# Projection matmuls of an attention phase: spread evenly over the steps, or eight ahead of each pair's first weighing

## What was changed

Both fills of a pair become one sequence of 16 matmuls, and each step takes two of them, after the step's score matmuls and ahead of its waits and its weighing. Steps 0 to 7 thus have two each and step 8 none; with one fill in a pair, steps 0 to 3 have two each. Before, the first fill ran whole in step 0, ahead of the wait for `av_evac`, and the second gave one matmul at the end of each of steps 1 to 8.

```diff
-            before, spread = pair_fills(*divmod(p, 8))
-            beside = iter(()) if spread is None else fill(spread)
+            beside = chain.from_iterable(fill(n) for n in pair_fills(*divmod(p, 8)) if n is not None)
             for k in range(9):
                 n = 9 * p + k
                 if n + 2 < NSTEP:
                     scores(n + 2)
+                next(beside, None)
+                next(beside, None)
                 if k == 0:
-                    if before is not None:
-                        for _ in fill(before):
-                            pass
                     if p >= 1:
                         pe.wait_ge(av_evac, 2 * p)
                     pe.wait_ge(e_done, n + 1)
                     weigh(p, 0)
                 elif k >= 2:
                     pe.wait_ge(e_done, n + 1)
                     inst = weigh(p, k - 1)
                     if k == 8:
                         inst.then_inc(av_ps, 1)
                     if k == 2:
                         weigh_band(p)
-                if k >= 1:
-                    next(beside, None)
```

More of the change, by code:

```diff
@@ L6 @@
 from contextlib import ExitStack
+from itertools import chain
 F32 = mybir.dt.float32
```

## The computation

```python
xn = layernorm(x)                       # x: 8 x 4096 x 1024
q, k, v = xn @ q_w, xn @ k_w, xn @ v_w  # 16 heads of 64
q = q * sigmoid(unity_scale)
scores = q @ k.T / sqrt(64)
allowed = (j % 4 == 0) | (abs(i - j) <= 8)
attn = softmax(where(allowed, scores, -inf)) @ v
x = x + (attn @ o_w + o_b) + ffn(xn)    # ffn: squared-relu channel mix, token shift
```

## Where the time went without the edit

| what | value |
|---|---|
| profiled execution, slowest core | 1412.34 us, span 1410.7 us (cores 1400.1 to 1410.7) |
| mean granted TensorE clock, that core | 0.977 |
| PE busy | 1302.8 us, 92% |
| ACT busy | 877.1 us, 62% |
| DVE busy | 635.8 us, 45% |
| exponentials, L573, 512 of them | 502.0 us, 1026 ns each |
| weighing matmuls, L704, 1024 of them | 309.8 us, 384 ns each |
| idle of TensorE ahead of L704 | 1.5 us |
| chain that ended last | PE 68%, ACT 18%, DMA 5%, issue 5% |

### Its profile

One profiled execution on the slowest core, in us unless ns is written; L12 is line 12 of the kernel. 1 busy time (PEld: TensorE's weight loads), 2 busy tenths in 40 slices (PEclk: granted clock), 3 DMA queues, 4 the chain that ended last, 5 costly groups with the idle time before them and its releaser, 6 DMA issues.

```text
span 1410.7 us, 20647 instructions; the slowest of 8 cores (1400.1 to 1410.7 us)
## 1 busy us (share of the span) xinstructions
PE 1302.8 (92%) x6912; PEld 524.2 (37%) x6912; DVE 635.8 (45%) x965; ACT 877.1 (62%) x1168; POOL 147.2 (10%) x151
## 2 busy tenths in 40 slices
PE   1939999999999999975899999999999999999995
PEld 1414444444444444432233333333333333333332
DVE  3513838383838383423244333444433344443342
ACT  0402424242424242410799999999999999999991
POOL 2101212222222121111000000000000000000000
PEclk9969999999999999997999999999999999999998
DMA  9973434343433332891304114132141221402202
GB/s 182 199 167 120 146 119 147 125 141 120 146 118 147 120 146 76 190 199 64 92 1 136 46 46 137 45 119 79 46 137 46 88 80 61 150 16 90 75 33 88
DMA packets 49035, 151.08 MB, mean 107 GB/s; under 512 B 4404, under 2 KB 12596, under 8 KB 46888
## 3 DMA queue, kind: packets, MB, share of 16 engines
q1 hardware_dynamic: 27832, 77.41, 18.6%
q0 software_dynamic: 21104, 72.36, 17.4%
HBM read 106.76 MB, written 57.67 MB: 117 GB/s over the span
## 4 chain that ended last, share of the span: by engine, by line
PE 68%; ACT 18%; DMA 5%; issue 5%; another core or an unknown queue 2%; DVE 1%; POOL 1%; ACTq 0%; SPq 0%; DVEq 0%; POOLq 0%
PE ps L593 36%; ACT W L573 13%; PE ps L704 11%; PE ps L696 7%; PE ps L654 5%; PE ps L665 5%; DMA B<-x 3%; ACT W L570 2%; ACT W L556 1%; ACT W L555 1%; DMA v_scr<-B 1%; PE ps L584 1%; DMA y_scr<-B 1%; PE ps L689 1%
## 5 line engine op out<-in xcount | busy, mean ns | idle before, releaser
L573 ACT ACTIVATE W<-ps 128x1024 bf16<-128x1024 f32 x512 | 502.0, 1026 | 14.9 <-PE ps L696 7.1
L593 PE MATMUL ps<-W,B 128*128 128x512 bf16 x1536 | 337.1, 380 | 15.5 <-DVE B L437 15.5
L704 PE MATMUL ps<-W,vs 128*128 128x512 bf16 x1024 | 309.8, 384 | 1.5 <-ACT W L573 1.5
L593 PE MATMUL ps<-B,W 128*128 128x512 bf16 x1024 | 230.6, 384 | 2.8 <-DVE B L362 1.6
L593 PEld LDWEIGHTS ps<-W,B 128*128 128x128 bf16 x1536 | 150.0, 98 | 196.6 <-issue 19.8
L459 DVE COPY W<-ps 128x512 f32<-128x512 f32 x64 | 44.3, 692 | 381.8 <-PE ps L704 381.8
L654 PE MATMUL ps<-B,W 128*128 128x512 bf16 x512 | 151.1, 388 | 10.3 <-DVE B L437 7.4
L665 PE MATMUL ps<-W 128*128 128x512 bf16 x512 | 151.2, 385 | 5.3 <-DVE W L467 5.3
L593 PEld LDWEIGHTS ps<-B,W 128*128 128x128 bf16 x1024 | 100.7, 99 | 123.7 <-issue 9.1
L549 ACT ACTIVATE B<-ps 128x512 f32<-128x512 f32 x64 | 38.2, 597 | 169.8 <-PE ps L593 142.5
L437 DVE TENSOR_TENSOR B<-B,ps 128x512 f32<-128x512 f32 x64 | 43.9, 686 | 175.4 <-POOL B L283 108.3
(11 more groups left out here) (68 smaller groups left out, 1021.0 us busy)
## 6 DMA issues: line engine op xcount, KB each, us to landing
B<-x SPq DMA_DIRECT2D x64, 512.0 KB, 6.8
y_scr<-B POOLq DMA_DIRECT2D x32, 512.0 KB, 3.2
B<-y_scr SPq DMA_DIRECT2D x32, 512.0 KB, 13.6
out<-B POOLq DMA_DIRECT2D x32, 512.0 KB, 3.0
B<-v_scr SPq DMA_DIRECT2D x30, 324.0 KB
v_scr<-B POOLq DMA_DIRECT2D x24, 384.0 KB, 3.1
xnT_scr<-B POOLq DMA_DIRECT2D x8, 1024.0 KB, 5.3
B<-xnT_scr SPq DMA_DIRECT2D x8, 1024.0 KB, 5.3
```

Source lines behind the costliest of these rows:

```text
L573: a.activation(pbuf[g % 4], src, AF.Exp).then_inc(e_done, 1)
L593: inst = pe.matmul(bank(group_bank(n)), weights(i), moving(i), start=(i == 0), stop=(i == 7))
L704: inst = pe.matmul(bank(4 + h), vs[:, g * 1536 + pr * 192 + 64 * h: g * 1536 + pr * 192 + 64 * h + 128], pbuf[g % 4][:, h * 512:(h + 1) * ...
```

## Timing with the edit

Run time went up by 3.9%.

The changed kernel takes 1466.83 us (median) against 1411.92 us for the kernel before in the same comparison; the ratio is 1.0387, 95% interval 1.0364 to 1.0411. It is slower by about 55 us, where 30 us were forecast.

The account below looks back on a forecast made before the run. TensorE was taken to set the pace in the attention phase, with ScalarE nearly as full. 1411.7 us plus 33 us of uncovered copy wait less 3 us from even portions gave 1442 us, range 1430 to 1452.

Parts of the forecast that it names:

- The mis-sized term: First weighing of each pair, waiting for VectorE's copies: 0.68 us of idle TensorE opens up, 33 us in 48 full pairs.
- the work in between: Between a pair's last weighing and the next pair's first: scores (0.32) and two matmuls (2 x 0.23), 0.78 us of cover.
- The pairs with eight matmuls: 16 pairs of the first and last tile: TensorE with the wait 10.1 us, under ScalarE's 11, so nothing lost.
- Double steps: Steps with two projection matmuls: they last about 1.29 us, and ScalarE, which had slack, does not starve further.
- The small gain (3 us): Matmuls in even portions less tight than a block (0.23 against 0.22 us each): under 0.1 us a pair, some 3 us.
- The way to the other side: ScalarE really paces TensorE's steps; even portions close 0.3 us gaps in 48 pairs, giving 1400 us; chance of faster 0.03.

## Looking back

### Why the way was right and the size half of what it was

**The main cause.** At each pair's start TensorE must wait until VectorE has copied two PSUM banks out. The eight matmuls of the old order ran in that wait; the even order leaves two. TensorE stands still there, the first weighing starts 1.02 us later than in an unbroken stream, and a pair with 16 projection matmuls takes 12.23 instead of 11.22 us, 48 times. With eight matmuls put back ahead of the wait, and the rest still two a step, the kernel took 1412.1 us; with the old order but seven of the eight behind the first weighing, 1468 to 1470 us; the old order took 1409.9 us beside both. TensorE's own work did not change.

**The mis-sized term.** The prediction took 0.68 us of idle in each full pair, 33 us in all; 1.01 us a pair were lost, 48.5 us in all. It was formed as the end of the last weighing to the end of the copies (1.46 us) less the work in between (0.78 us). The first part was right: in the changed kernel the last weighing ends at 1040.62 + 0.61 = 1041.23 us and the copies at 1042.69, again 1.46 us. The rest was not. From the end of the copies to the start of the weighing at 1042.94 pass 0.25 us, which the prediction left out. Behind an idle the two matmuls of the weighing take 0.59 us from start to end; in an unbroken stream they move the end of TensorE's work on by only 0.43 us, since they start 0.16 us before the matmul ahead of them ends. The prediction counted from end to end and left out these 0.16 us. The work in between was 0.32 us of scores and 0.54 us for the two matmuls behind them, 0.86 and not 0.78: 0.08 less. 0.68 + 0.25 + 0.16 - 0.08 = 1.01 us. The 0.25 us could be read in no row of the old kernel's pair start, because eight matmuls hid it. The Trainium skill (Perfetto Trace Analysis, Per-engine timelines) names a part of it: the end that the profiler reports for a VectorE instruction lies before its semaphore update has reached the other engines. The trace agrees: the first weight load follows the copy's end by 0.22 us.

**The pairs with eight matmuls** were forecast to lose nothing, since ScalarE was given 11 us a pair and TensorE with its wait only 10.1. They lost 0.30 us (10.31 to 10.61 us). Both numbers were off. ScalarE's was a sum of durations, 9 x 1.03 us and more, but its exponentials overlap in the records: seven of them take 6.50 us in such a pair, 0.93 us each, so ScalarE needs about 10.3. The prediction's own figures pointed there: (693.9 - 48 x 11.30) / 15 = 10.1 us for such a pair (10.4 with the 11.22 us that most full pairs take), not 11. And TensorE's side carried the same missing 0.33 us, which makes 10.5 of its 10.1; the last 0.1 us was not traced. That TensorE is the limit in these pairs now was shown by cutting the divide, which left them at 10.61 us; with the copies cut as well they fell to 9.68.

**Double steps** (1.29 us of TensorE against one exponential) were said to cost nothing, and this part held. In the changed kernel ScalarE stood still up to 0.27 us in each, most of the 61.7 us of idle ahead of its exponentials, and TensorE did not wait for it. With eight matmuls first and four double steps a pair took 11.27 us; the 0.05 us over the old order stood at score matmuls in steps without projection matmuls. With all eight double steps and both waits cut away it took 11.30 us; the 0.08 us are what the short copies leave of the wait, since the hand-over of 0.25 us stays when the copy is short. The small gain (3 us) that was forecast from even portions did not come. The terms together: 48.5 + 14 x 0.30 = 52.7 us, where the prediction had 33 + 0 - 3 = 30.

**What the prediction did not see** is that the old block covered a second wait. ScalarE's divide stands between the exponentials of steps 2 and 3, and TensorE, two steps ahead, meets it at its scores of step 3. When the copies were cut from 512 to 64 columns in the even order, only 12 of the 55 us came back (1454.9 us), since TensorE then came 0.78 us late at that point; with copies and divide both cut it took 1405.7 us; with the divide alone, 1464.2 us. In the even order the two waits run at the same time, so this second one adds nothing to the measured loss. It only bars a cheaper cure.

**The way to the other side** that was named, ScalarE as the true pace-setter with gains from even portions, did not happen: no run with even portions beat 11.22 us a full pair.

The idle time did not lower TensorE's clock in the stretches looked at. One stretch before (first row) and one after, with PE, PEld, DVE, ACT and POOL busy us, then granted clock:

```profile
1040.00:1130.00 90.00, 90.00 (x514) 31.75 (x513) 37.10 (x58) 86.25 (x98) 2.13 (x4) 1.00 0.25 83
```

```profile
1064.00:1162.00 98.00, 89.57 (x504) 30.78 (x512) 36.86 (x56) 85.26 (x97) 2.13 (x4) 1.00 0.23 76
```

It stands at the upper level, 2.4 GHz, in both. The Trainium skill (TensorE: Matmul & The Clock Gate, Back-to-back issue gap) gives 512 / 2.4 + 2.5, about 216 ns, for a lone gap between such matmuls at that clock. The trace agrees: weighings in a stream take 0.43 us for two. For a stream in which each matmul has its own weight load the Trainium skill gives about 131 ns in the same section. This is such a stream and the trace differs: 0.43 us for two, and the measurement decides.

What stays open: why score matmuls of the last steps take 0.05 us more where no projection matmuls are left, and the last 0.1 us of the pairs with eight.

### What to carry to other kernels

Work that can be placed freely is best kept for the waits, and a block ahead of a wait is not unevenness but cover: before spreading it, add up what lies between the last use of a buffer and its next, and set against it the whole way back, with copy, hand-over to the waiting engine (0.25 us here) and the overlap with the matmul ahead that an idle takes away (0.16 us). Take a wait that shows no idle for a candidate too, when the block that is to be moved stands in it. And when one wait is taken away, look again at the rest, for a second one may have been running beside it.

### What the runs showed of the hardware that was not expected

- From the end of VectorE's copy to the start of the waiting matmul passed 0.25 or 0.26 us, in the changed kernel, with seven matmuls moved behind the weighing, and with copies of an eighth of the columns.
- Two matmuls of 512 columns behind an idle took 0.59 us from start to end, and added 0.43 us in an unbroken stream.
- A copy of 128x64 out of PSUM took 0.22 us, one of 128x512 0.69 us: an eighth of the columns for a third of the time.
- Exponentials of 1.02 to 1.07 us each ran 0.93 us apart (6.50 us for seven) when ScalarE had its work waiting.
- The profile named ScalarE's exponential as the end of a wait that was for VectorE's copies, where it ended 0.10 us later than they did; where it ended sooner, the copy was named.
